# Attention maxima of heads 8 to 15 taken from a second stack of q and k, two heads per column of the array

### What does this kernel compute?

```python
h = one_hot(x, 8000) @ e                                  # x [4, 512] -> h [4, 512, 256]
a = layernorm(h)
q, k, v = ((a @ W.T).reshape(4, 512, 16, 16) for W in (Wq, Wk, Wv))
energy = einsum('bqhd,bkhd->bhqk', q, k)                  # 16 heads of width 16
attn = softmax(energy / sqrt(256), axis=-1)
h = h + einsum('bhqk,bkhd->bqhd', attn, v).reshape(4, 512, 256)
h = h + ffn(layernorm(h), W_r, W_k, W_v, mu_r, mu_k)      # token mixing with the row before, sigmoid gate, relu^2
```

### What does the change do?

The matmuls for the maxima of heads 8 to 15 no longer read the stack. A second pair of tiles holds, for these heads, three slots of 16 rows: slots (q part, k part) = (0,0), (0,1), (1,0). Even heads stand in rows 0 to 47, odd heads in rows 64 to 111, and each matmul names its rows of the array by `tile_position`. Twelve more DMAs on SyncE's queue fill these tiles. The transposed scores of heads 8 to 15 still use the first stack; its SyncE fills for them move behind the second and third transfer of maxima, and the loads of three weights behind the fourth to sixth. The two GpSimd fills for them stay where they were.

```diff
+PAIR_TERMS = 3
...
+        q_pair, k_pair = sb("q_pair", [P, NH // PAIR, TQ], BF16), sb("k_pair", [P, NH // PAIR, T], BF16)
...
+        def fill_pair(engine, parity, is_k, part, slot):
+
+            pair, parts = (k_pair, k_part) if is_k else (q_pair, q_part)
+            first = parity * P // 2 + slot
+            engine.dma_start(pair[first:first + (D - 1) * PAIR_TERMS + 1:PAIR_TERMS, :, :],
+                             parts[parity:P:PAIR, 1, part, :]).then_inc(pair_filled, 16)
+
...
             sp.wait_ge(part1_ready, K1 + 1)
-            fill(nc.sync, 1, False, 0, 0, filled[1])
-            fill(nc.sync, 1, False, 1, 2, filled[1])
-            fill(nc.sync, 1, True, 0, 0, filled[1])
-            fill(nc.sync, 1, True, 1, 1, filled[1])
-            fill(nc.sync, 1, False, 1, 3, filled[1])
-            fill(nc.sync, 1, False, 0, 4, filled[1])
-            fill(nc.sync, 1, True, 1, 3, filled[1])
-            fill(nc.sync, 1, True, 0, 5, filled[1])
+            for parity in range(PAIR):
+                fill_pair(nc.sync, parity, True, 0, 0)
+                fill_pair(nc.sync, parity, True, 1, 1)
+                fill_pair(nc.sync, parity, True, 0, 2)
+            fill_pair(nc.sync, 0, False, 0, 0)
+            fill_pair(nc.sync, 0, False, 0, 1)
+            fill_pair(nc.sync, 0, False, 1, 2)
             sp.wait_ge(taken["mT"], 1)
             fill_maxima(nc.sync, 0)
-            sp.wait_ge(part2_late, 2)
-            fill(nc.sync, 1, False, 2, 5, filled[1])
-            fill(nc.sync, 1, True, 2, 4, filled[1])
+            fill_pair(nc.sync, 1, False, 0, 0)
+            fill_pair(nc.sync, 1, False, 0, 1)
+            fill_pair(nc.sync, 1, False, 1, 2)
             for G in range(1, GROUPS):
                 sp.wait_ge(taken["mT"], G + 1)
                 fill_maxima(nc.sync, G)
-                for m in (WR, WF, WO)[G - 1:G]:
+                if G == 1:
+                    fill(nc.sync, 1, False, 0, 0, filled[1])
+                    fill(nc.sync, 1, False, 1, 2, filled[1])
+                    fill(nc.sync, 1, True, 0, 0, filled[1])
+                    fill(nc.sync, 1, True, 1, 1, filled[1])
+                if G == 2:
+                    fill(nc.sync, 1, False, 1, 3, filled[1])
+                    fill(nc.sync, 1, False, 0, 4, filled[1])
+                    fill(nc.sync, 1, True, 1, 3, filled[1])
+                    fill(nc.sync, 1, True, 0, 5, filled[1])
+                    sp.wait_ge(part2_late, 2)
+                    fill(nc.sync, 1, False, 2, 5, filled[1])
+                    fill(nc.sync, 1, True, 2, 4, filled[1])
+                for m in (WR, WF, WO)[G - 3:G - 2] if G >= 3 else ():
                     nc.sync.dma_start(wT[:, m], w[:, m]).then_inc(w_loaded[m], 16)
...
-                if n in (GH, GH * FIRST[1]):
-                    stack_filled(head // NH)
+                if n == GH:
+                    stack_filled(0)
+                if head >= NH:
+                    if n == GH * FIRST[1]:
+                        pe.wait_ge(pair_filled, 16 * 2 * 2 * PAIR_TERMS)
+                    nth, row = (head - NH) // PAIR, head % PAIR * (P // 2)
+                    rows = slice(row, row + PAIR_TERMS * D)
+                    mm(ps_mx[n % 2][:], q_pair[rows, nth, own(t)], k_pair[rows, nth, :], start=True, stop=True,
+                       tile_position=(row, 0)).then_inc(mx_ready, 1)
+                    return
                 mm(ps_mx[n % 2][:], q_stack[0:KS, head, own(t)], k_stack[0:KS, head, :], start=True, stop=True
                    ).then_inc(mx_ready, 1)
```

More of the change, by code:

```diff
@@ L201, in build @@
         v_full, v_ready = sem("v_full"), sem("v_ready")
-        masked_ready = sem("masked_ready")
+        masked_ready, pair_filled = sem("masked_ready"), sem("pair_filled")
         filled, filled_pool = sems("filled", NC), sems("filled_pool", NC)
```

### What does the profiler show before the change?

The page is one execution under the profiler, slowest core; times in us unless marked ns, Lnnn a source line. Parts: engine busy times, 40 slices in busy tenths (PEclk is TensorE's granted clock), DMA queues, the critical chain, the costliest instruction groups (busy, mean ns, idle before and its releaser), DMA issues.

```text
span 69.4 us, 1872 instructions; the slowest of 8 cores (69.4 to 70.4 us)
## 1 busy us (share of the span) xinstructions
PE 61.1 (88%) x716; PEld 45.4 (65%) x716; DVE 48.2 (69%) x127; ACT 34.1 (49%) x70; POOL 28.8 (41%) x62
## 2 busy tenths in 40 slices
PE   0899999999589699999799999999999997979940
PEld 0899998899435126876445666665558955958920
DVE  2285499057999986726698578787765859878860
ACT  0070447785430017647175897874859854321410
POOL 5188765277099270200202064738778066030000
PEclk9999999999999999999999999999999999999998
DMA  0779531416778654120513050000000000000022
GB/s 0 53 217 188 139 85 21 131 32 157 213 209 230 167 126 128 35 76 1 156 22 130 0 151 12 5 1 5 11 0 1 9 0 0 0 0 0 0 76 76
DMA packets 5082, 4.96 MB, mean 72 GB/s; under 512 B 978, under 2 KB 4082, under 8 KB 5074
## 3 DMA queue, kind: packets, MB, share of 16 engines
q1 hardware_dynamic: 4722, 3.94, 22.0%
q0 software_dynamic: 352, 0.92, 5.4%
HBM read 2.18 MB, written 0.26 MB: 35 GB/s over the span
## 4 chain that ended last, share of the span: by engine, by line
PE 60%; DVE 19%; issue 7%; POOL 5%; ACT 4%; POOLq 1%; DVEq 0%
PE ps_mx L837 13%; DVE neg_max L637 10%; PE ps_st L926 10%; PE ps_mx L898 7%; PE ps_pv L946 7%; PE ps_st L866 4%; ACT probs L539 3%; PE ps_mx L857 3%; DVE halo_q_heads L621 2%; PE ps_st L847 2%; DVE k_rest L607 2%; PE ps_bg L968 2%; PE ps_bg L857 2%; DVE k_part L600 1%; POOL rden L399 1%
## 5 line engine op out<-in xcount | busy, mean ns | idle before, releaser
L637 DVE TENSOR_REDUCE neg_max<-ps_mx 128x1 f32<-128x512 f32 x32 | 20.5, 684 | 6.7 <-PE ps_mx L898 6.7
L539 ACT ACTIVATE probs<-ps_st 128x1024 f32<-128x1024 f32 x16 | 16.2, 1021 | 2.9 <-PE ps_st L926 2.4
L837 PE MATMUL ps_mx<-ident_b 128*128 128x128 bf16 x110 | 9.1, 263 | 1.9 <-POOL ident_b L325 1.9
L837 PEld LDWEIGHTS ps_mx<-ident_b 128*128 128x128 bf16 x110 | 8.8, 123 | 1.9 <-POOL ident_b L325 1.9
L926 PE MATMUL ps_st<-q_stack,k_stack 98*128 98x128 bf16 (+1 forms) x128 | 9.8, 220 | 0.0
L898 PE MATMUL ps_mx<-k_stack,q_stack 96*128 96x512 bf16 x28 | 9.1, 382 | 0.7 <-DVE neg_max L637 0.5
L926 PEld LDWEIGHTS ps_st<-q_stack,k_stack 98*128 98x128 bf16 (+1 forms) x128 | 7.9, 99 | 1.9 <-issue 1.6
L355 POOL CAST m_part<-neg_max 128x4 bf16<-128x4 f32 x8 | 1.5, 187 | 17.2 <-DVE neg_max L637 17.2
L946 PE MATMUL ps_pv<-probs,v_aug 128*32 128x128 f32 x192 | 7.5, 278 | 0.1
L946 PEld LDWEIGHTS ps_pv<-probs,v_aug 128*32 128x32 f32 x192 | 4.6, 109 | 2.6 <-issue 2.0
L473 ACT COPY mT<-ps_bg 8x128 bf16<-8x128 bf16 x7 | 1.8, 253 | 7.1 <-PE ps_bg L964 7.1
(11 more groups left out here) (151 smaller groups left out, 109.8 us busy)
## 6 DMA issues: line engine op xcount, KB each, us to landing
wT<-w SPq DMA_DIRECT2D x6, 256.0 KB, 2.9
k_stack<-k_part SPq DMA_DIRECT2D x10, 128.0 KB, 2.4
q_stack<-q_part SPq DMA_DIRECT2D x10, 64.0 KB, 2.1
k_stack<-k_part POOLq DMA_DIRECT2D x2, 128.0 KB, 2.6
q_stack<-q_part POOLq DMA_DIRECT2D x2, 64.0 KB, 2.2
q_stack<-mT SPq DMA_DIRECT2D x8, 2.0 KB
out<-y SPq DMA_DIRECT2D x1, 128.0 KB, 1.8
out<-y SPq DMA_DIRECT2D x2, 64.0 KB, 1.5
```

Source lines behind the costliest of these rows:

```text
L539: nc.scalar.activation(probs[:, first:first + PAIR].rearrange("p h t q -> p (h t q)"), ps_st[s % 2][:].rearrange("p h t q -> p (h t q)"), ...
L637: nc.vector.tensor_reduce(neg_max[:, n:n + 1], ps_mx[n % 2][:], AX.X, ALU.max, negate=True).then_inc(mx_reduced, 1)
L837: mm(bank[:, 0:P], ident_b[:], ident_b[:], start=True, stop=True)
```

### How fast was the old version?

| what | value |
|---|---|
| median of three runs | 72.29 us |
| the profiled execution's own time | 72.32 us |
| its spans, core by core | 69.4 to 70.4 us |
| span of core 7, the longest, whose timelines are used below | 70.4 us |
| page (core 0, span 69.4 us): PE (TensorE matmul) busy | 61.1 us, 88% |
| page: DVE (VectorE) busy | 48.2 us, 69% |
| page: ACT (ScalarE) busy | 34.1 us, 49% |
| page: POOL (GpSimd) busy | 28.8 us, 41% |
| page: maxima matmuls with 96 rows, 28 of them | 9.1 us, 382 ns each from first input to last output |
| page: reductions of the maxima, 32 of them | 20.5 us, 684 ns each |
| page: DMA issues for the stacks from SyncE | 10 of 128 KB, 10 of 64 KB |

### What did the forecast say?

The prediction took TensorE to set the pace from 37 to 50 us. From 72.29 us it took 0.30 us for overlapping pairs and added 0.10 us of waiting for fills, giving 72.1 us, range 71.4 to 72.8 us.

### Faster or slower?

The changed kernel takes 73.50 us, median of six runs (72.92 to 74.38), against 72.36 us (72.14 to 72.74) of the kernel before. By the ratio the kernel is slower by 0.9%; the lower end of the interval is just under 0.5%. The profiled execution took 72.92 us.

What follows compares the result with a forecast made beforehand.

Steps and rivals of the forecast that it cites:

- no change as the likeliest outcome: Whole kernel: a time within 0.5% of before, chance 0.41, against 0.33 for faster and 0.26 for slower.
- the sum: Whole kernel: 72.29 us before, less 0.30 us from overlapping pairs, plus 0.10 us waiting for fills, gives 72.1 us.
- The other 1.29 us of each step unchanged: TensorE's 1.72 us step outside its two maxima matmuls, which take about 0.43 us: claimed to keep its length.
- The bank that holds back the second matmul: Second bank is free 1.71 us after a pair begins, once VectorE has reduced; the next second matmul cannot start sooner.
- six steps with pairs: Steps where even and odd heads share the array: 0.21 us less per pair, 1.3 us in all before limits.
- the forecast gain: Last pair about 0.25 us earlier over steps 7 to 10, earlier pairs adding 0.05 us at most: 0.30 us.
- The late fills: SyncE fills behind the second and third transfers of maxima: claimed to cost 0.1 us of waiting at step 6.
- the strongest way to the other side: Fills land 1 us after step 6 wants them, TensorE stands still, kernel ends at 73.0 us; slower has chance 0.26.

### Why was the prediction wrong?

The prediction was 72.1 us, and no change as the likeliest outcome; measured were 73.5 us in the median and a ratio of 1.0087. The main cause is that TensorE's clock falls from 1.00 to 0.50 on about a third of the cores, for about 3.4 us between 36 and 41 us, and the time is that of the slowest core. With the matmuls of the change alone, on the DMAs of before, the clock fell on 29 of 80 cores (ten runs of eight), these spanned 71.12 us against 69.66 us for the rest, and the time was 73.38 us, ratio 1.0143.

The stretch ahead of the falls, on core 7 of the kernel before: its timeline, and its window from 34 to 35 us (length, busy us of PE, PEld, DVE, ACT and POOL, granted clock, DMA share, GB/s):

```profile
34.78 0.22 PE L964 MATMUL ps_bg<-ident_b,m_part 128*8 128x128 bf16 x1 [0.47 <-POOL m_part L357]
```

```profile
34.00:35.00 1.00, 0.53 (x4) 0.17 (x4) 0.64 (x4) 0.00 (x0) 0.39 (x2) 1.00 0.79 219
```

- **The clock was not a term of the sum, and this is the step that failed.** Every term was taken at the full clock, which the profile before shows as 1.00 throughout that stretch. The matmuls that the change shortens stand in a thin stretch: TensorE waits 0.47 us until 34.8 us on core 7 before, and is busy for 0.53 us of the window from 34 to 35 us. Exchanging 96 rows for 48 there was enough for the falls; eight 128x128 matmuls put into that wait of the changed kernel took them away again, from 17 of 48 cores to 0 of 80. The Trainium skill, "TensorE: Matmul & The Clock Gate", Part 1, says that the gate goes by how busy the engine has recently been, and its table has two states, 4/8 and 8/8. The two levels agree with the 0.50 and 1.00 of the traces. Busy time as the profile counts it does not settle it: with all pairs on the same rows, one after the other, TensorE was as busy from 35 to 36 us as before, 0.95 us, and 18 of 40 cores fell. With matmuls over 64 rows in their place 4 of 32 cores fell, and with 65 rows none in ten of eleven runs; in the eleventh two cores of one die had a mean clock of 0.85, which is not explained. Whether a divided array by itself or the short stops around these matmuls make the clock fall is open.
- **"The other 1.29 us of each step unchanged" failed too.** A step has transposed scores, a pair of maxima matmuls and weighted sums, and the forecast shortened the pair alone. The pair does cost 0.21 us less (0.32 instead of 0.53 us until the sums follow), but it starts 0.10 us later behind the transposed scores (0.55 instead of 0.45 us), since the array has to go from undivided to two tiles of rows. With matmuls over 64 rows in place of the 96 the same 0.1 us appears, with 65 rows it does not. The way back costs as much where transposed scores follow a single matmul (0.32 instead of 0.22 us). The Trainium skill, "TensorEngine Tiling (Array Packing)", Key Properties, says that a change of tiling mode drains TensorE; the traces agree, with 0.1 us.
- **The bank that holds back the second matmul was right, some readings beside it were not.** The forecast counted six steps with pairs, worth 1.3 us, and expected 0.25 to 0.30 us to be left. The timeline shows seven pairs, nominally 1.5 us, and TensorE was not quite without idle time: between 37.6 and 37.8 us it is idle for 0.14 us on core 7 before, inside the row of a pair. Steps do alternate: 0.87 us from transposed scores to sums where the pair runs side by side, 1.16 us where it is held back, 0.98 us before. But over four such steps nothing is left: from step 7 to step 11 core 4 needs 6.71 us (43.15 to 49.86), and 6.72 us before (43.18 to 49.90). From maximum 12 to the sums at 55 us it needs 22.09 us (32.87 to 54.96), and 21.95 us before (32.95 to 54.90). With the matmuls of the change alone, cores that keep their clock span 69.66 us against 69.6 us. That the 0.10 us ahead of each pair is what took the forecast gain is argued from these lines; no run takes the stop away alone.
- **The late fills were seen and put too low.** The forecast was 0.1 us of waiting at step 6 for the fills moved behind the third transfer of maxima, and about 1 us as the strongest way to the other side. Core 3 of the profiled run waited 0.88 us; with the eight matmuls put into the wait, six of eight cores waited 0.96 to 1.25 us, and that kernel, with no fall at all, had a ratio of 1.0051. The issues came as forecast: the fourth transfer went out 0.12 us later than before on core 3 (39.04 against 38.92 us) and 0.35 us later on core 4 (39.03 against 38.68 us), forecast 0.24 us. So it was the landing that was mis-sized: the median from issue to landing was 2.4 us for such fills before, and here step 6 could start only 4.1 us (42.51 less 38.41) after the last of them was issued. Why it is so late on some cores was not tested: with the same DMAs and 96-row matmuls no core of the profiled run waited, and the ratio was 1.0032, with 1 within its interval.

### What carries over to other kernels?

Here maxima matmuls over 48 or 64 rows kept the clock up less well than those over 65 or 96 rows, which took the same time one after the other. Where the profile shows a thin stretch at full clock, look at the granted clock of every core after the change, and count cores, since the slowest sets the time. Price each change between undivided and divided array by the gap between neighbouring matmuls in the trace, here 0.1 us each, before counting on the 0.2 us that a pair saves. And when matmuls wait for banks that another engine frees, work out the next free time of the bank first: by that estimate only 0.25 to 0.30 us of a nominal 1.3 us were left, even without the other costs.

### What did the runs show of the hardware?

- Two matmuls over 64 rows and two over 65 take the same 0.60 us, but in the same place the first make TensorE stop for 0.1 us, and its clock fell on 4 of 32 cores; the second did neither in ten of eleven runs (in the eleventh two cores had a deeper loss, not explained).
- Two 48-row matmuls of 512 columns, at rows 0 and 64 and into two banks, end in 0.39 us together, as long as one alone.
- A stretch at 0.50 lasted from 36.6 to 40.0 us and cost 1.3 us; 0.45 us of full-width matmuls about 3 us earlier avoided such stretches on 80 of 80 cores, against 17 of 48 without it.
- A 128 KB fill between parts of the on-chip memory, 2.4 us in the median, held back its reader until 4.1 us after its issue on one core of the changed kernel, and 4.5 us (43.05 less 38.54) on core 1 of the changed kernel with eight matmuls put into the wait at 33.5 us.
